# Channel-major expert outputs, ScalarE evacuation, and the scatter ahead of all row gathers in GpSimd's program

## What was changed

The experts' outputs are computed channel-major: the second matmul has the weights as its stationary operand and 512 tokens as its columns, two experts share the 128 partitions, and ScalarE adds the bias while it moves the result out of PSUM (VectorE's `outputs` is gone). The scratch tensor in DRAM has the channels first. In the finish phase TensorE transposes each 128-token piece back into PSUM, in parts of four token columns with three PSUM buffers, and VectorE's scaling reads PSUM. In GpSimd's program the four early chunks of row gathers are gone from their place ahead of the scatter; the loop behind it now runs over all 16 chunks.

```diff
...
-        b2 = sb("f_b2", [128, EXPERTS * C])
+        b2 = sb("f_b2", [2 * C, PAIRS])
         z = sb2("f_z", [C, ZT])
         hid = [sb(f"f_hid{e}", [128, ZT]) for e in range(EXPERTS)]
-        y = sb2("f_y", [128, ZT // 128, EXPERTS * C])
+        y = sb2("f_y", [2 * C, PAIRS, ZT])
         psH = [ctx.enter_context(nc.psum_tensor(f"f_psH{e}", [128, ZT], F32)) for e in range(EXPERTS)]
-        psY = [ctx.enter_context(nc.psum_tensor(f"f_psY{i}", [128, ZT // 128, EXPERTS * C], F32)) for i in range(2)]
+        psY = [ctx.enter_context(nc.psum_tensor(f"f_psY{i}", [2 * C, PAIRS, ZT], F32)) for i in range(2)]
...
-        y_view = y_dram.rearrange("(p k j) c -> k p j c", p=128, j=ZT // 128)
+        y_view = y_dram.rearrange("r c (k x) -> k c r x", x=ZT)
...
-                for s in range(AHEAD):
-                    gather(0, s)
                 pool.wait_ge(const_in, 48)
                 pool.indirect_dma_start(out=b_first[:], out_offset=None, in_=adst_dram,
                                         in_offset=bass.IndirectOffsetOnAxis(ap=first_ix[:, 0:1], axis=0)).then_inc(b_gathered, 16)
...
                 pool.wait_ge(b_placed, 16 * 128)
                 pool.wait_ge(b_gathered, 16)
                 pool.dma_start(b_dram.rearrange("(p x) h -> p x h", p=128)[:, 0, :], b_first[:]).then_inc(b_placed, 16)
-                with pool.Fori(1, NFC // AHEAD) as turn:
+                with pool.Fori(0, NFC // AHEAD) as turn:
                     for s in range(AHEAD):
                         gather(turn, s)
...
-                def outputs(t_slot, par):
-
-                    dve.wait_ge(y_ready[par], t_slot + 1)
-                    dve.wait_ge(y_out[par], t_slot * 16)
-                    dve.tensor_tensor(y[par][:], psY[par][:], b2[:].unsqueeze(1).to_broadcast([128, ZT // 128, EXPERTS * C]),
-                                      ALU.add).then_inc(y_done[par], 1)
 
                 def scans(turn, s):
 
...
 
                 with dve.Fori(0, NFC // AHEAD) as turn:
                     for s in range(AHEAD):
-                        for q in range(s * PER, (s + 1) * PER):
-                            outputs(turn * (AHEAD // 2 * PER) + q // 2, q % 2)
                         scans(turn, s)
-                outputs(NFC // 2 * PER, 0)
...
-                    act.wait_ge(y_done[par], turn * PER + q // 2 + 1)
+                    k = turn * PER + q // 2
+                    act.wait_ge(y_ready[par], k + 1)
+                    act.wait_ge(y_out[par], k * 16)
+                    for r in range(PAIRS):
+                        m = act.activation(y[par][:, r], psY[par][:, r], ACT.Identity, bias=b2[:, r:r + 1])
+                    m.then_inc(y_done[par], 1)
+                    act.wait_ge(y_done[par], k + 1)
                     act.dma_start(y_view[t], y[par][:]).then_inc(y_out[par], 16)
...
-                        for j in range(ZT // 128):
-                            m = pe.matmul(psY[par][:, j, e * C:(e + 1) * C], hid[e][:, j * 128:(j + 1) * 128], w2[:, e, :],
-                                          start=True, stop=True)
+                        half = e % 2 * C
+                        m = pe.matmul(psY[par][half:half + C, e // 2, :], w2[:, e, :], hid[e][:], start=True, stop=True)
...
-        SLOTS, CHUNK = 5, 8
+        SLOTS, CHUNK, PART, RING = 5, 8, 4, 3
...
+        PARTS_AT = [(k, a, min(a + PART, hi)) for k, (lo, hi) in enumerate(CHUNKS_AT) for a in range(lo, hi, PART)]
+        parts_to = lambda k: sum(1 for i, _, _ in PARTS_AT if i < k)
...
-        y = [sb(f"y{i}", [128, CHUNK, EXPERTS, C]) for i in range(SLOTS)]
+        y = [sb(f"y{i}", [2 * C, PAIRS, CHUNK * 128]) for i in range(SLOTS)]
...
+        psG = [ctx.enter_context(nc.psum_tensor(f"g_psG{i}", [128, PART, EXPERTS, C], F32)) for i in range(RING)]
...
-                    sp.dma_start(y[s][:, 0:hi - lo], y_view[:, lo:hi]).then_inc(y_in[s], 16)
+                    sp.dma_start(y[s][:, :, 0:(hi - lo) * 128], y_view[:, :, lo * 128:hi * 128]).then_inc(y_in[s], 16)
...
-                    n = hi - lo
                     dve.wait_ge(y_in[s], loads(k))
                     wait(dve, halved, k - 1)
-                    dve.tensor_tensor(scaled[k % 2][:, 0:n], y[s][:, 0:n], gate[:, lo:hi, :].unsqueeze(3).to_broadcast([128, n, EXPERTS, C]),
-                                      ALU.mult).then_inc(scale_done, 1)
+                    for i in range(parts_to(k), parts_to(k + 1)):
+                        a, b = PARTS_AT[i][1:]
+                        dve.wait_ge(y_turned, i + 1)
+                        dve.tensor_tensor(scaled[k % 2][:, a - lo:b - lo], psG[i % RING][:, 0:b - a],
+                                          gate[:, a:b, :].unsqueeze(3).to_broadcast([128, b - a, EXPERTS, C]), ALU.mult).then_inc(scale_done, 1)
...
+                for i, (k, a, b) in enumerate(PARTS_AT):
+                    s, lo = k % SLOTS, CHUNKS_AT[k][0]
+                    pe.wait_ge(y_in[s], loads(k))
+                    wait(pe, scale_done, i - RING + 1)
+                    for j in range(a, b):
+                        for r in range(PAIRS):
+                            m = pe.transpose(psG[i % RING][:, j - a, 2 * r:2 * r + 2, :].rearrange("p e c -> p (e c)"),
+                                             y[s][:, r, (j - lo) * 128:(j - lo + 1) * 128], ident[:])
+                    m.then_inc(y_turned, 1)
...
-    y = dram("y", [TOKENS, EXPERTS * C])
+    y = dram("y", [PAIRS, 2 * C, TOKENS])
...
```

More of the change, by code:

```diff
@@ L113 @@
 EXPERTS, GHEADS = 4, 4
+PAIRS = EXPERTS // 2
 GH = GHEADS * EXPERTS
@@ L1523, in _ @@
                 sp.dma_start(first_ix[:], first_dram).then_inc(const_in, 16)
-                sp.dma_start(b2[:], io["ffn_b2"].to_broadcast([128, EXPERTS * C])).then_inc(const_in, 16)
+                sp.dma_start(b2[:], io["ffn_b2"]).then_inc(const_in, 16)
                 sp.wait_ge(zeroed, 1)
@@ L1693, in _ @@
                 act.wait_ge(weights_in, 48)
+                act.wait_ge(const_in, 48)
                 def gelus(turn, q, load):
@@ L1797, in finish_phase @@
         res = [sb(f"res{i}", [128, CHUNK, C]) for i in range(SLOTS)]
-        psT = ctx.enter_context(nc.psum_tensor("g_psT", [GH, 5, 128], F32))
-        psC = ctx.enter_context(nc.psum_tensor("g_psC", [128, 3, GH], F32))
+        psTC = ctx.enter_context(nc.psum_tensor("g_psTC", [128, 1024], F32))
+        psT = psTC[0:GH, 0:640].rearrange("p (k x) -> p k x", k=5)
+        psC = psTC[:, 640:640 + 3 * GH].rearrange("p (k x) -> p k x", k=3)
+        psG = [ctx.enter_context(nc.psum_tensor(f"g_psG{i}", [128, PART, EXPERTS, C], F32)) for i in range(RING)]
         const_in = sem("const_in"); ix_in = sem("ix_in"); widened = sem("widened"); turned = sem("turned"); step = sem("step")
@@ L1807, in finish_phase @@
         y_in = [sem(f"y_in{i}") for i in range(SLOTS)]; out_done = [sem(f"out_done{i}") for i in range(SLOTS)]
-        scale_done = sem("scale_done"); halved = sem("halved"); mixed = sem("mixed"); res_ready = sem("res_ready")
-        y_view = y_dram.rearrange("(p j) (e c) -> p j e c", p=128, e=EXPERTS)
+        scale_done = sem("scale_done"); y_turned = sem("y_turned"); halved = sem("halved"); mixed = sem("mixed"); res_ready = sem("res_ready")
+        y_view = y_dram.rearrange("r c x -> c r x")
         out_rows = out_dram.rearrange("n h w c -> (n h w) c")
@@ L1897, in _ @@
                 dve.wait_ge(turned, 1)
-                done(dve.tensor_copy(wt[:], psT[:]))
+                done(dve.tensor_copy(wt[:], psT))
                 dve.tensor_tensor(cont[:, 1:128], wt[:, 3, 1:128], wt[:, 4, 0:127], ALU.is_equal)
@@ L1918, in _ @@
                 dve.wait_ge(turned_back, 1)
-                done(dve.tensor_copy(carry[:], psC[:]))
+                done(dve.tensor_copy(carry[:], psC))
                 dve.wait_ge(fix_in, 16)
@@ L2005, in halve @@
                     n = hi - lo
-                    dve.wait_ge(scale_done, k + 1)
+                    dve.wait_ge(scale_done, parts_to(k + 1))
                     wait(dve, mixed, k - 1)
@@ L2103, in host_layout @@
     out["ffn_w2"] = f(ffn("W2").transpose(1, 0, 2))
-    out["ffn_b2"] = f(ffn("b2").reshape(1, EXPERTS * C))
+    out["ffn_b2"] = f(ffn("b2").reshape(PAIRS, 2 * C).T)
     out["edges"] = f(ffn("edge_index"))
```

## The computation

```python
def _forward(x, edge_index, W_gat, att_src, att_dst, b_gat, ln_gamma, ln_beta, W1, b1, W2, b2):
    h = (x_flat @ W_gat).reshape(M, HEADS, NUM_EXPERTS)
    src = jnp.concatenate([edge_index[0], loops])
    dst = jnp.concatenate([edge_index[1], loops])
    a_src = (h * att_src).sum(-1)
    a_dst = (h * att_dst).sum(-1)
    e = jax.nn.leaky_relu(a_src[src] + a_dst[dst], negative_slope=0.2)
    e_max = jax.ops.segment_max(e, dst, num_segments=M)
    ee = jnp.exp(e - e_max[dst])
    denom = jax.ops.segment_sum(ee, dst, num_segments=M)
    alpha = ee / (denom[dst] + 1e-16)
    agg = jax.ops.segment_sum(h[src] * alpha[:, :, None], dst, num_segments=M).reshape(M, HEADS * NUM_EXPERTS) + b_gat
    scores = _layernorm(agg, ln_gamma, ln_beta).reshape(M, HEADS, NUM_EXPERTS).mean(1)
    topk_s, topk_i = jax.lax.top_k(scores.reshape(Bc, Nc, NUM_EXPERTS), TOP_K)
    w = jax.nn.softmax(topk_s, axis=-1)
    for ei in range(NUM_EXPERTS):
        g = jnp.where(topk_i == ei, w, 0.0).sum(-1)
        hh = jax.nn.gelu(x @ W1[ei] + b1[ei], approximate=False)
        out = out + g[..., None] * (hh @ W2[ei] + b2[ei])
    return out
```

## Baseline

| | |
|---|---|
| time, median of 3 runs | 5613.43 us (5610.14 to 5614.77) |
| the profiled execution | 5609.94 us, span 5608.4 us |
| busy in the span: PE, DVE, ACT, POOL | 53%, 49%, 26%, 52% |
| edge phase (first to last instruction) | about 2450 to 5322 us |
| mean of L1634, evacuation of a 128x1024 tile from PSUM by DVE | 1217 ns |
| granted TensorE clock from 2800 us on | 0.50 |

### Profiler output for the unedited kernel

One profiled execution on the slowest core, in us unless ns is written; L12 is line 12 of the kernel. 1 busy time (PEld: TensorE's weight loads), 2 busy tenths in 40 slices (PEclk: granted clock), 3 DMA queues, 4 the chain that ended last, 5 costly groups with the idle time before them and its releaser, 6 DMA issues. The chain is left out here.

```text
span 5608.4 us, 60647 instructions
## 1 busy us (share of the span) xinstructions
PE 2955.5 (53%) x16592; PEld 2101.0 (37%) x16592; DVE 2736.9 (49%) x4302; ACT 1454.5 (26%) x5678; POOL 2932.9 (52%) x3274
## 2 busy tenths in 40 slices
PE   2788889887799999768720058133332123332000
PEld 0445445444788888656510035122221012222000
DVE  5888888874699999659800024011111101111177
ACT  0234333343688888210000012000000000000000
POOL 1000000000566666447777757777777777777665
PEclk9778888886899999555555555555555555555555
DMA  6656665564566666341111023111111111111144
GB/s 154 84 90 99 94 94 94 91 94 77 91 100 104 101 103 100 91 122 11 16 17 8 3 61 91 17 37 37 37 37 32 14 36 37 35 35 32 22 166 138
DMA packets 583689, 378.96 MB, mean 68 GB/s; under 512 B 404995, under 2 KB 524851, under 8 KB 577747
## 3 DMA queue, kind: packets, MB, share of 16 engines
q1 hardware_dynamic: 384376, 214.49, 17.3%
q10 hardware_dynamic: 89403, 109.89, 11.2%
q0 software_dynamic: 109728, 52.69, 8.0%
HBM read 231.75 MB, written 144.24 MB: 67 GB/s over the span
## 5 line engine op out<-in xcount | busy, mean ns | idle before, releaser
L1569 POOL DMA_INDIRECT e_row<-scratch_table,e_edge x2048 | 1978.1, 966 | 703.9 <-issue 670.3
L1749 PE MATMUL f_psY<-f_w,f_hid 128*128 128x64 f32 x1568 | 347.3, 423 | 1842.5 <-ACT f_hid L1700 1842.5
L1749 PEld LDWEIGHTS f_psY<-f_w,f_hid 128*128 128x128 f32 x1568 | 338.1, 332 | 1917.3 <-ACT f_hid L1700 1791.9
L964 POOL MEMSET a_wproj<- 128x128 f32 x1 | 0.2, 209 | 1375.4 <-POOLq L161 1375.4
L1651 DVE TENSOR_TENSOR e_e<-e_row,e_b 128x512 f32<-128x512 f32 x16 | 11.2, 699 | 1323.9 <-DMA e_row<-scratch_table,e_edge 1323.7
L1077 ACT ACTIVATE prob<-psS,low 128x100 f32<-128x100 f32 x1568 | 514.3, 374 | 62.2 <-DVE low L1110 62.2
L472 PE MATMUL psH<-h,c_w 128*128 128x448 f32 x1008 | 509.7, 593 | 3.9 <-ACT h L584 2.1
L1708 ACT ACTIVATE e_weight<-e_drop 128x1024 f32<-128x1024 f32 x16 | 16.9, 1056 | 1856.0 <-DVE e_drop L1664 1856.0
L808 DVE SCALAR_TENSOR_TENSOR acc<-psE,acc 128x896 f32<-128x896 f32 x392 | 425.7, 1086 | 44.6 <-PE psE L489 37.3
L489 PE MATMUL psE<-stack,c_w 75*128 75x448 bf16 x896 | 348.8, 429 | 142.3 <-DVE acc L808 127.3
L1012 PE MATMUL psS<-keys,q_exp 84*128 84x100 f32 x3136 | 390.3, 275 | 38.5 <-DMA keys<-in_kfeat 38.3
(11 more groups left out here) (281 smaller groups left out, 5528.3 us busy)
## 6 DMA issues: line engine op xcount, KB each, us to landing
stack<-scratch_parts ACTq DMA_DIRECT2D x504, 112.0 KB
e_row<-scratch_table,e_edge POOLq DMA_INDIRECT x2048
scratch_y<-f_y ACTq DMA_DIRECT2D x49, 512.0 KB
scratch_state<-e_state SPq DMA_DIRECT2D x16, 1536.0 KB, 6.0
g_y<-scratch_y SPq DMA_DIRECT2D x24, 1024.0 KB, 8.2
val<-scratch_vpad SPq DMA_DIRECT2D x672, 35.0 KB
scratch_parts<-h2p ACTq DMA_DIRECT2D x56, 336.0 KB, 3.3
keys<-scratch_kpad SPq DMA_DIRECT2D x112, 155.0 KB
```

The lines of the kernel that those rows point to most:

```text
L1569: pool.indirect_dma_start(out=row[s][:, f, :], out_offset=None, in_=table_dram, in_offset=bass.IndirectOffsetOnAxis(ap=edge[s][:, 0, f:f + ...
L1749: m = pe.matmul(psY[par][:, j, e * C:(e + 1) * C], hid[e][:, j * 128:(j + 1) * 128], w2[:, e, :], start=True, stop=True)
```

## Forecast, written ahead of the run

The prediction took GpSimd's stream of indirect transfers to set the end. It summed 5613 + 317 (later last gather) - 10 (shorter sum gathers) = 5920 us, a little less if some gathers keep the early pace: 5915 us, range 5865 to 5940.

## On the chip

New time over old: 1.0493, so slower.

The changed kernel takes 5888.52 us (median of 8 runs, 5880.68 to 5897.05), the kernel before in the same measurement 5611.91 us (8 runs, 5600.14 to 5619.61): 1.0493 times the time before, 95% interval 1.0481 to 1.0504, or 277 us slower. The profiled execution has a span of 5890.9 us against 5608.4 us, 282.5 us more.

The account below looks back on a forecast made before the run.

Parts of the forecast that it names:

- main mechanism: GpSimd's edge phase: nothing to issue until the positions at 2782.9 us; loses 329 us of cover, regains 30.2 us of wait.
- The cover that was lost: GpSimd before the scatter: histogram no longer hidden behind four chunks' gathers, scatters start at 2783.2 us; 329 us of cover lost.
- What came back: GpSimd behind the scatter: the 30.2 us in which it waited for an edge buffer is regained.
- The pace of the gathers: Edge loop on GpSimd: 2048 row gathers at the 1.30 us of the loop before take 2664 us, ending near 5620.
- The predicted shift of the last gather: End of GpSimd's row gathers: near 5620 us, 317 us later than before; some 260 us at the early pace.
- the store behind the scatter: GpSimd behind the 128 scatters: the wait and the small store take some 5 us more before the first row gather.
- a gain of 10 us: Finish phase: scaling that reads PSUM could shorten the sum gathers, averaging 1.28 us, by 10 us in all.
- The rival named: GpSimd's gathers issued every 1.15 us instead of 1.30, ending near 5311, kernel about 5611 us; faster 0.01, same 0.01.

## Afterwards

### Why the prediction was right

The prediction said 5915 us, 5865 to 5940, and slower with a chance of 0.98; the kernel takes 5888.5 us. Its main mechanism held: GpSimd loses the gathers that covered the wait for the scatter's positions, and gets the wait for an edge buffer back. Three terms of its sum were too large, and one wait in the finish phase was not in it.

**The main cause.** The changed kernel is slower because GpSimd, whose indirect transfers set the pace of the whole edge phase, has in its program's order nothing to issue until the scatter's positions exist (the places in DRAM for the destination terms, which VectorE and TensorE work out by a histogram). In the kernel before, that histogram ran under the first 512 row gathers. In the kernel after, GpSimd stands still for 313.5 us, and all 2048 gathers come behind that. With this order alone changed in the kernel before, the wait was 313.7 us and the kernel 287.6 us slower than the kernel before beside it. With the order alone put back in the changed kernel, it took 5590.1 us against 5603.6 us for the kernel before. The channel-major experts are no part of the loss.

**The cover that was lost.** The prediction let the scatter start at 2783.2 us, the time at which the positions were ready before. In the profile after it starts at 2778.4, though the phase began 2.6 us later: counted from the phase's start, 325.8 us instead of 333.3. The histogram is quicker with no gathers beside it. The 512 comparisons of the histogram, before and after:

```profile
L1609 DVE TENSOR_TENSOR i_hot<-i_values,i_digit 128x1024 bf16<-128x1024 bf16 x512 | 319.3, 701 | 0.3 <-DVE i_values L1601 0.3
```
```profile
L1608 DVE TENSOR_TENSOR i_hot<-i_values,i_digit 128x1024 bf16<-128x1024 bf16 x512 | 309.6, 689 | 0.3 <-DVE i_values L1600 0.3
```

From first to last it takes 309.5 to 309.6 us in the three traces with no row gathers beside it, and 319.3 to 319.7 us in the three with them.

**What came back.** The prediction counted 30.2 us for the edge-buffer wait behind the scatter; that wait is 0.65 us after. That the wait comes from too many early gathers is borne out: with two chunks ahead of the scatter the wait is 0.3 us, and with four it is 30.6 us again. A fifth chunk's gathers need a buffer that is free only once VectorE has scanned the first chunk, and no chunk can be scanned before the scatter. (VectorE's scans are its work on a chunk's gathered rows and scattered terms.)

**The pace of the gathers was the term most mis-sized.** The prediction charged all 2048 gathers the 1.30 us of the loop before, 2664 us; they took 2651.6 us, 1.295 each, just 3.2 us more than the 2048 of before did in two pieces. Two paces exist, and they go with VectorE's scans, not with the gather's place in the program. Three stretches of 128 gathers each in the trace after (us, POOL busy, TensorE clock, DMA share, GB/s): the first chunk, then the third and the fourth:

```profile
2948.22:3111.18 162.96, 120.97 (x128) 0.50 0.11 11
3276.29:3442.36 166.07, 124.13 (x128) 0.55 0.16 33
3442.36:3607.32 164.96, 123.00 (x128) 0.55 0.16 33
```

The same of the kernel before, its third chunk, its fifth and its twelfth:

```profile
2779.55:2942.35 162.80, 120.87 (x128) 0.50 0.13 21
3305.64:3478.59 172.95, 131.00 (x128) 0.50 0.30 86
4472.89:4639.16 166.27, 124.25 (x128) 0.50 0.16 33
```

A chunk's 128 gathers take about 163 us while nothing is scanned and about 166 with one chunk's scans beside them. The fifth chunk of the kernel before, beside which the scans of three waiting chunks were caught up, took 173. The timeline after shows where most of it goes: in each chunk's scans one multiplication of two SBUF operands, `e_part`, with a lengthened gather beside it.

```profile
3120.50 2.27 DVE L1662 TENSOR_TENSOR e_part<-e_row,e_weight 128x2048 f32<-128x2048 f32 x1
3121.68 1.91 POOL L1570 DMA_INDIRECT e_row<-scratch_table,e_edge  x1 [0.30 <-issue]
3123.89 0.95 POOL L1570 DMA_INDIRECT e_row<-scratch_table,e_edge  x1 [0.31 <-issue]
```

The trace after has 15 such gathers, one to each such multiplication beside the gathers, of 1.91 to 3.37 us (mean 2.86), about 1.9 us each above the 0.94 of an undisturbed one. The kernel before has 14, since its first chunk's multiplication fell into the wait for the edge buffer:

```profile
3289.28 2.27 DVE L1670 TENSOR_TENSOR e_part<-e_row,e_weight 128x2048 f32<-128x2048 f32 x1
```

So the 12 chunks of the loop before carried the scans of 14 chunks, and the 16 chunks after carry those of 15. The prediction charged the denser rate to all. That the slowing goes with VectorE's scans is read from these rows, not tried alone.

**The sum for the last row gather then closes.** The predicted shift of the last gather was 317 us. Less 7.5 for the quicker histogram, 12.4 for the pace, and 3 for the store behind the scatter (put at 5 us, in fact 2), it is 294 us, as measured from the start of the phase.

**The finish phase.** The prediction put a gain of 10 us there, on the ground that reading PSUM might shorten the sum gathers (GpSimd's 128 transfers that fetch the edge sums). They did shorten, by 21.7 us in all, of which 9.0 us were given back behind them: 12.7 us net. That 10 lies so near is in part luck: the gain was twice the size, and the loss behind it stood at nothing. A look at both timelines shows the first part. Before, the scaling of two 128x2048 pieces from SBUF, with the gathers beside it:

```profile
5370.69 1.25 POOL L1871 DMA_INDIRECT g_sums<-scratch_state,g_end_ix  x1 [0.30 <-issue]
5371.11 4.49 DVE L2000 TENSOR_TENSOR g_scaled<-g_y,g_gate 128x2048 f32<-128x2048 f32 x2
5372.25 2.02 POOL L1871 DMA_INDIRECT g_sums<-scratch_state,g_end_ix  x1 [0.30 <-issue]
5374.58 1.90 POOL L1871 DMA_INDIRECT g_sums<-scratch_state,g_end_ix  x1 [0.30 <-issue]
5376.78 1.00 POOL L1871 DMA_INDIRECT g_sums<-scratch_state,g_end_ix  x1 [0.30 <-issue]
```

After, the same work in four pieces from PSUM:

```profile
5666.52 4.62 DVE L2001 TENSOR_TENSOR g_scaled<-g_psG,g_gate 128x1024 f32<-128x1024 f32 x4
5667.66 1.00 POOL L1870 DMA_INDIRECT g_sums<-scratch_state,g_end_ix  x1 [0.30 <-issue]
...
5668.96 1.00 POOL L1870 DMA_INDIRECT g_sums<-scratch_state,g_end_ix  x1 [0.30 <-issue]
5670.27 1.00 POOL L1870 DMA_INDIRECT g_sums<-scratch_state,g_end_ix  x1 [0.30 <-issue]
```

VectorE's time is nearly the same (4.49 and 4.62 us), but a gather beside it takes 1.00 instead of 1.90 to 2.02 us. With the changed kernel's scaling reading SBUF again, the 128 sum gathers took 199.1 instead of 181.2 us, which shows the source operand as the cause of 17.9 of the 21.7 us. The Trainium skill, page "SBUF — State Buffer", section "Who interferes with whom", says that a VectorE instruction with two SBUF inputs contends with a GpSimd instruction that reads SBUF, and one with at most one SBUF input, outside VectorE's two-port modes, does not; for these sum gathers, and for the row gathers beside `e_part`, the traces agree. For the histogram's comparisons, which also have two SBUF inputs, they agree only in part: the comparisons took 3% longer, and the gathers beside them in the kernel before stayed at 0.94 us.

The part given back lies between the sum gathers and VectorE's last block of gates, which comes behind the previous block's last tokens. In the trace after, the last sum gather starts at 5831.10, and those tokens still wait for their load and their transposes:

```profile
5831.10 0.99 POOL L1870 DMA_INDIRECT g_sums<-scratch_state,g_end_ix  x1 [0.30 <-issue]
...
5837.64 3.68 PE L2060 MATMUL g_psG<-g_ident,g_y 128*128 128x128 f32 x16 [8.76 <-DMA g_t<-scratch_t]
5839.74 1.23 DVE L2001 TENSOR_TENSOR g_scaled<-g_psG,g_gate 128x1024 f32<-128x1024 f32 x1 [4.01 <-PE g_psG L2060]
...
5849.17 0.29 DVE L1939 TENSOR_TENSOR g_score<-g_row,g_adst 128x128 f32<-128x128 f32 x1
```

Before:

```profile
5557.61 0.99 POOL L1871 DMA_INDIRECT g_sums<-scratch_state,g_end_ix  x1 [0.30 <-issue]
5557.93 2.29 DVE L2000 TENSOR_TENSOR g_scaled<-g_y,g_gate 128x2048 f32<-128x2048 f32 x1 [3.49 <-DMA g_t<-scratch_t]
...
5566.81 0.29 DVE L1940 TENSOR_TENSOR g_score<-g_row,g_adst 128x128 f32<-128x128 f32 x1
```

The last block starts 17.1 us after the last sum gather's end (5832.1); before it started 8.2 us after (5566.8 against 5558.6). That is the 9 us, and the prediction did not have this wait. The shorter gathers are the smaller part of it. With the scaling reading SBUF again and the transposes still in place, the gathers took 199.1 us, nearly as before, and the last block still started 13.9 us after them. So some 3 us go with the shorter gathers and some 6 with the new path from the load to the scaling. One piece of that path stands in the rows: VectorE starts 2.1 us after TensorE's transposes do (5837.64 to 5839.74), where before it started as soon as the load was there. The rest of it was not tried alone.

**The other side.** The rival named was a quicker issue of gathers once nothing ran beside them, 1.15 us each. Beside an idle VectorE most gathers came 1.25 us after each other, both before and after, and over all 2048 the average was 1.295 us; that rival was never near.

### What to carry to other kernels

An engine whose instruction stream sets the end should not stand at a wait: put in front of a dependent instruction just as much independent work as lasts until its input is ready. Too little leaves the engine idle before it (no gathers ahead: 313 us here), and too much delays what depends on it until buffers run out (512 gathers ahead: a wait of 30.6 us; 256 gathers ahead: 5.4 us idle before the scatter and 0.3 behind it). Where a change joins a reordering with a rewrite, account for both by themselves: here the rewrite alone won 13.5 us and the order alone lost 287.6.

### What the runs showed of the hardware

- An indirect transfer's issue on GpSimd took 1.00 us beside VectorE reading fp32 data from PSUM, and 1.90 to 2.02 us beside the same multiplication with both inputs in SBUF. The row gathers beside another such multiplication (`e_part`, 128x2048 fp32, 2.27 us) took 1.91 to 3.37 us.
- The histogram's bf16 comparisons, also with both inputs in SBUF, left the gathers beside them at a mean of 0.94 us each, as beside an idle VectorE; they themselves took 319.3 instead of 309.6 us. So two SBUF inputs alone do not tell what a gather will lose; what differs between the two cases (length of the instruction, type, or what the gather writes) was not tried.
- GpSimd's issue of the row gathers had a gap of 3.1 to 3.4 us once in each 128, in straight code and in the loop alike, which makes an average of 1.27 us out of a pitch of 1.25. What causes it no run here shows.

```profile
3088.24 0.94 POOL L1570 DMA_INDIRECT e_row<-scratch_table,e_edge  x1 [0.30 <-issue]
3092.47 0.94 POOL L1570 DMA_INDIRECT e_row<-scratch_table,e_edge  x1 [3.29 <-issue]
```
